# An attention and feed-forward block on one core: the input kept in copy, narrower sums, GpSimd's order around the norm roots, and another queue for the identity

**Trace summary.** One profiled execution on the slowest core, in us unless ns is written; L12 is line 12 of the kernel. 1 busy time (PEld: TensorE's weight loads), 2 busy tenths in 40 slices (PEclk: granted clock), 3 DMA queues, 4 the chain that ended last, 5 costly groups with the idle time before them and its releaser, 6 DMA issues. The chain is left out here.

```text
span 320.5 us, 7458 instructions
## 1 busy us (share of the span) xinstructions
PE 307.9 (96%) x2805; PEld 281.4 (88%) x2805; DVE 198.1 (62%) x400; ACT 190.8 (60%) x533; POOL 183.4 (57%) x226
## 2 busy tenths in 40 slices
PE   7899998999999799999999999999999999999996
PEld 3677887879889798997999998998999999999995
DVE  2768859866888666867866556867855332333332
ACT  2585898887876326567664415567665325766630
POOL 3478999685959611455558611364558513566650
PEclk9999999999999999999999999999999999999999
DMA  5827275565434301131131401122132303233001
GB/s 140 275 42 232 66 191 165 139 205 132 135 120 122 98 2 65 35 93 64 44 99 44 122 2 65 35 77 65 60 98 70 95 2 100 66 99 95 5 0 65
DMA packets 30705, 29.12 MB, mean 91 GB/s; under 512 B 13008, under 2 KB 19536, under 8 KB 30672
## 3 DMA queue, kind: packets, MB, share of 16 engines
q1 hardware_dynamic: 29584, 28.54, 31.0%
q10 hardware_dynamic: 1088, 0.13, 0.3%
HBM read 26.56 MB, written 2.10 MB: 89 GB/s over the span
## 5 line engine op out<-in xcount | busy, mean ns | idle before, releaser
L536 PE MATMUL f_ps<-xn_hi,w_hi 128*128 128x256 f32 x448 | 128.2, 287 | 3.3 <-issue 1.7
L537 PE MATMUL f_ps<-xn_hi,w_lo 128*128 128x256 f32 x448 | 124.6, 279 | 0.0
L1019 POOL TENSOR_TENSOR w_lo<-w_raw,w_hi 128x512 fp32r<-128x512 f32 x78 | 100.3, 1293 | 35.1 <-DVE w_hi L763 34.6
L539 PE MATMUL f_ps<-xn_lo,w_hi 128*128 128x256 f32 x432 | 120.4, 279 | 0.0
L890 ACT ACTIVATE w_raw<-w_raw,scl 128x128 f32<-128x128 f32 x344 | 107.2, 390 | 1.0 <-DMA w_raw<-w_dram 1.0
L536 PEld LDWEIGHTS f_ps<-xn_hi,w_hi 128*128 128x128 f32 x448 | 84.1, 188 | 11.1 <-issue 10.2
L537 PEld LDWEIGHTS f_ps<-xn_hi,w_lo 128*128 128x128 f32 x448 | 84.3, 188 | 0.0
L539 PEld LDWEIGHTS f_ps<-xn_lo,w_hi 128*128 128x128 f32 x432 | 81.2, 188 | 0.0
L1051 POOL TENSOR_TENSOR h_lo<-h,h_hi 128x256 fp32r<-128x256 f32 x56 | 41.4, 739 | 66.5 <-ACT h_hi L927 64.4
L740 DVE SCALAR_TENSOR_TENSOR tg<-th,f_ps 128x256 f32<-128x256 f32 x56 | 23.5, 419 | 72.4 <-ACT th L918 72.3
L918 ACT ACTIVATE th<-f_ps 128x256 f32<-128x256 f32 x56 | 21.1, 378 | 50.2 <-PE f_ps L539 45.9
(11 more groups left out here) (137 smaller groups left out, 398.2 us busy)
## 6 DMA issues: line engine op xcount, KB each, us to landing
w_raw<-w_dram SPq DMA_DIRECT2D x87, 256.0 KB, 2.7
xs<-xr_dram SPq DMA_DIRECT2D x8, 256.0 KB, 4.2
out_dram<-xs SPq DMA_DIRECT2D x6, 256.0 KB, 2.3
kt<-kd_dram SPq DMA_DIRECT2D x28, 32.0 KB, 2.7
out_dram<-xs SPq DMA_DIRECT2D x4, 128.0 KB, 1.9
vp<-vd_dram SPq DMA_DIRECT2D x16, 16.0 KB, 2.5
e<-sel_dram SPq DMA_DIRECT2D x2, 64.0 KB, 2.7
e<-mask_dram SPq DMA_DIRECT2D x1, 128.0 KB, 3.9
```

Of the source, the lines that this page charges most:

```text
L536: pe.matmul(dst, w_hi[:, ring, kind, o, :], xn_hi[:, b % 2, o, :], start=(o == 0), stop=False)
L537: pe.matmul(dst, w_lo[:, ring, kind, o, :], xn_hi[:, b % 2, o, :], start=False, stop=False)
L539: last = pe.matmul(dst, w_hi[:, ring, kind, o, :], xn_lo[:, b % 2, o, :], start=False, stop=(o == OCTS - 1))
L1019: pool.tensor_tensor(w_lo[:, slot, kind, :, :], w_raw[:, kind, k % RAW, :, :], w_hi[:, slot, kind, :, :].bitcast(F32), ALU.subtract).then_ ...
```

**Starting point.**

- median of 3 runs (lowest to highest): 322.36 us (321.85 to 322.84)
- the profiled execution, its own time: 322.62 us
- its span in the profile: 320.5 us
- TensorE busy (matmuls): 307.9 us, 96%
- VectorE busy: 198.1 us, 62%
- ScalarE busy: 190.8 us, 60%
- GpSimd busy: 183.4 us, 57%
- granted TensorE clock: 1.00 of full speed in all stretches asked for

**Computes.**

```python
def block(x, ctx, mask, w1, s1, w3, s3, w2, s2):
    x = x + xattn(layernorm(x), ctx, ctx, mask)   # softmax(q k^T / 4 + mask) v
    n = layernorm(x)
    return x + (silu(n @ deq(w1, s1).T) * (n @ deq(w3, s3).T)) @ deq(w2, s2).T
```

**Modification.** Six edits. The identity is fetched through ScalarE's DMA queue, and the input is first in the sync engine's. ScalarE copies the first sequence's turned input from PSUM into a free part of `xs` (`keep`) and later back into PSUM (`bring_again`), where TensorE adds the turned attention to it; before, TensorE turned the input a second time. The softmax sums of the first sequence use patterns of 40 columns (`ones_q`) so that the sums of eight heads' octets lie in 128 columns, not 512. GpSimd takes one early weight piece after the second norm's roots that it took ahead of them, and one after the third's. In the steps GpSimd adds the attention ahead of the low part of the hidden values, and takes a slot's weight pieces ahead of the norm roots. The third sequence's first norm turns back in slot 42 (`SLOTS`), not 41.

```diff
-NORM_AT = {..., (2, 0): (36, 41), ...}
+NORM_AT = {..., (2, 0): (36, SLOTS), ...}
+        ones_q = th[:, 0:OCTS * 40].rearrange("p (o x) -> p o x", x=40)
 # sync
-            sp.dma_start(sel_raw[:, HALVES, :], sel[:, HALVES, :]).then_inc(in_ident, 16)
             load_x(0)
...
+                    if k == 5:
+                        sp.wait_ge(x_again, 2)
                     load_x((k + 3) // 4)
 # tensor: half_sums
-                sums = half_out(j)[1][:, i * S:(i + 1) * S]
-                for r in range(4):
-                    last = pe.matmul(sums[32 * r:32 * r + 32, :], ones_p[...], weights[:, r, :], start=True, stop=True, ...)
+                sums = half_out(j)[1][:, 0:TILE]
+                patterns = ones_q[:, :, :].rearrange("p o x -> p (o x)")
+                for o in range(2):
+                    for r in range(4):
+                        last = pe.matmul(sums[32 * r:32 * r + 32, :], patterns[:, 32 * (2 * i + o):32 * (2 * i + o + 1)],
+                                         weights[:, r, o * TILE:(o + 1) * TILE], start=(i == 0 and o == 0),
+                                         stop=(i == 1 and o == 1), skip_group_check=True)
 # tensor: the stream's turn for the second norm
-            def sum_turn_input(j):
-                for o in range(OCTS):
-                    last = pe.matmul(t_bank(0, 1, j, True)[...], xs[:, o, tokens(0, j)], ident[:, :], start=(o == 0), stop=False, ...)
-                last.then_inc(xs_read, 1)
-            def sum_turn_attention(j):
+            def sum_turn(j):
+                pe.wait_ge(x_again, j + 1)
                 pe.wait_ge(a_done, 2 * j + 2)
 # vector: normalise, half_weigh
+                else:
+                    dve.wait_ge(x_kept, k + 1)
...
-                link(dve.transpose(blocks, sums.rearrange("p (a c) -> p a c", c=32)))
-                link(dve.reciprocal(inv[:, :, :], blocks.rearrange("p a (w d) -> p a w d", w=2)[:, :, :, 0]))
+                link(dve.transpose(blocks, sums[:, 0:TILE].rearrange("p (a c) -> p a c", c=32)))
+                link(dve.reciprocal(inv[:, :, :].rearrange("p (o a) w -> p o a w", o=OCTS),
+                                    blocks.rearrange("p a (o z) -> p o a z", z=8)[:, :, :, 0:2]))
 # scalar
+            def keep(j):
+                act.wait_ge(ln_stat, j + 1)
+                act.activation(kept(j), t_bank(0, 0, j).rearrange(...), ACT.Copy).then_inc(x_kept, 1)
+            def bring_again(j):
+                if j == 0:
+                    act.wait_ge(x_kept, 2)
+                    act.wait_ge(e_done, 4)
+                act.activation(t_bank(0, 1, j, True).rearrange(...), kept(j), ACT.Copy).then_inc(x_again, 1)
...
+            act.dma_start(sel_raw[:, HALVES, :], sel[:, HALVES, :]).then_inc(in_ident, 16)
...
+            keep(0)
+            keep(1)
             first_half(0, 0)
...
-            early(5, 6, 7, 8)
+            early(5)
+            bring_again(0)
+            bring_again(1)
+            early(6, 7, 8)
 # gpsimd
             def attention(slot):
...
-                if slot - 1 in TURN:
-                    roots_of(*TURN[slot - 1])
...
                 for third in range(3):
+                    if n < STEPS - CHUNKS:
+                        attention(3 * n + third)
                     if third == 1 and n > 0:
                         low_hidden(n - 1)
-                    if n < STEPS - CHUNKS:
-                        attention(3 * n + third)
                     for k, kind in PIECES.get(3 * n + third - 2, []):
                         low(k, kind)
+                    if 3 * n + third - 1 in TURN:
+                        roots_of(*TURN[3 * n + third - 1])
...
-            for m in range(7):
+            for m in range(6):
                 early(m)
             root_of(2)
             root_of(3)
-            for m in range(7, EARLY):
-                early(m)
+            early(6)
+            early(7)
             roots_of(1, 0)
+            early(8)
```

More of the change, by code:

```diff
@@ L107 @@
 VALUE = {at + 5: q for q, at in OCTET_AT.items()}
-NORM_AT = {(1, 0): (None, 4), (1, 1): (35, 39), (2, 0): (36, 41), (2, 1): (SLOTS + 30, SLOTS + 35),
+NORM_AT = {(1, 0): (None, 4), (1, 1): (35, 39), (2, 0): (36, SLOTS), (2, 1): (SLOTS + 30, SLOTS + 35),
            (3, 0): (SLOTS + 32, SLOTS + 38), (3, 1): (2 * SLOTS + 30, 2 * SLOTS + 35)}
@@ L221, in build @@
         xn_lo_done = sem("xn_lo_done")
-        xs_read = sem("xs_read")
+        x_kept = sem("x_kept")
+        x_again = sem("x_again")
         tok_done = sem("tok_done")
@@ L275, in y_bank, with kept @@
             return s_ps[:, o, 0:S] if b == B - 1 else y_ps[:, o // 2, o % 2 * S:(o % 2 + 1) * S]
+        def kept(j):
+            return xs[:, :, 2 * S + j * TILE:2 * S + (j + 1) * TILE]
         def tokens(b, j):
@@ L445, in half_sums @@
                 weights = half_exp(j, i)[1]
-                sums = half_out(j)[1][:, i * S:(i + 1) * S]
-                for r in range(4):
-                    last = pe.matmul(sums[32 * r:32 * r + 32, :], ones_p[:, :, :].rearrange("p w d -> p (w d)"), weights[:, r, :],
-                                     start=True, stop=True, skip_group_check=True)
+                sums = half_out(j)[1][:, 0:TILE]
[5 more added lines that the diff above has]
+                                         stop=(i == 1 and o == 1), skip_group_check=True)
                 if i == 1:
@@ L462, in half_values @@
                 last.then_inc(v_done, 1)
-            def sum_turn_input(j):
-                for o in range(OCTS):
-                    last = pe.matmul(t_bank(0, 1, j, True)[:, o * P:(o + 1) * P], xs[:, o, tokens(0, j)], ident[:, :],
-                                     start=(o == 0), stop=False, skip_group_check=True)
-                last.then_inc(xs_read, 1)
-            def sum_turn_attention(j):
+            def sum_turn(j):
+                pe.wait_ge(x_again, j + 1)
                 pe.wait_ge(a_done, 2 * j + 2)
@@ L622, in _ @@
             for j in range(2):
-                sum_turn_input(j)
-                sum_turn_attention(j)
+                sum_turn(j)
             for j in range(2):
@@ L690, in half_weigh @@
                 values, sums = half_out(j)
-                blocks = xn[:, 2 * j:2 * j + 2, :].rearrange("p o s -> p (o s)").rearrange("p (a c) -> p a c", c=32)
+                blocks = xn[:, 2 * j:2 * j + 2, :].rearrange("p o s -> p (o s)")[:, 0:TILE].rearrange("p (a c) -> p a c", c=32)
                 inverse = x_tok[:, j, :]
                 dve.wait_ge(sums_done, j + 1)
-                link(dve.transpose(blocks, sums.rearrange("p (a c) -> p a c", c=32)))
-                link(dve.reciprocal(inv[:, :, :], blocks.rearrange("p a (w d) -> p a w d", w=2)[:, :, :, 0]))
+                link(dve.transpose(blocks, sums[:, 0:TILE].rearrange("p (a c) -> p a c", c=32)))
+                link(dve.reciprocal(inv[:, :, :].rearrange("p (o a) w -> p o a w", o=OCTS),
+                                    blocks.rearrange("p a (o z) -> p o a z", z=8)[:, :, :, 0:2]))
                 link(dve.transpose(inverse.rearrange("p (a w d) -> p a w d", w=2, d=16),
@@ L811, in _ @@
             normalise(0, 0, 1)
-            dve.wait_ge(const_pool, 8)
+            dve.wait_ge(const_pool, 11)
             token_maxima(0)
@@ L859, in exponent @@
                 act.activation(e[:, q % EXPS, :, :], e[:, q % EXPS, :, :], ACT.Exp, scale=SCALE).then_inc(e_done, 1)
+            def keep(j):
+                act.wait_ge(ln_stat, j + 1)
+                act.activation(kept(j), t_bank(0, 0, j).rearrange("p (o t) -> p o t", o=OCTS), ACT.Copy).then_inc(x_kept, 1)
+            def bring_again(j):
+                if j == 0:
+                    act.wait_ge(x_kept, 2)
+                    act.wait_ge(e_done, 4)
+                act.activation(t_bank(0, 1, j, True).rearrange("p (o t) -> p o t", o=OCTS), kept(j), ACT.Copy).then_inc(x_again, 1)
             def half_exponent(j, i):
@@ L1011, in half_add @@
                 pool.wait_ge(x_turned, j + 1)
-                pool.wait_ge(xs_read, j + 1)
                 stream = xs[:, :, tokens(0, j)]
@@ L1067, in _ @@
             pool.memset(tops[:, :, :, :, :], 0.0).then_inc(const_pool, 1)
+            pool.memset(ones_q[:, :, :], 0.0).then_inc(const_pool, 1)
+            pool.wait_ge(const_pool, 5)
             pool.memset(ones_p[0:64, 0, :], 1.0).then_inc(const_pool, 1)
             pool.memset(ones_p[0:64, 1, :], 0.0).then_inc(const_pool, 1)
-            pool.wait_ge(const_pool, 6)
+            pool.memset(ones_q[0:64, :, 0:1], 1.0).then_inc(const_pool, 1)
+            pool.wait_ge(const_pool, 8)
             pool.memset(ones_p[64:128, 0, :], 0.0).then_inc(const_pool, 1)
             pool.memset(ones_p[64:128, 1, :], 1.0).then_inc(const_pool, 1)
-            pool.wait_ge(const_pool, 8)
+            pool.memset(ones_q[64:128, :, 1:2], 1.0).then_inc(const_pool, 1)
+            pool.wait_ge(const_pool, 11)
             pool.wait_ge(pick_done, 1)
```

**Estimate beforehand.** The prediction took the prologue chain to the first feed-forward matmul and TensorE's 1.66 us wait at 107.94 us as bounds. Gains of 0.3 + 0.8 + 1.5 = 2.6 us gave 322.4 to 319.7 us, range 318.6 to 321.5.

**After the run.** The kernel now needs 0.99% less time.

| | before | changed |
|---|---|---|
| median (lowest to highest), us | 322.37 (321.85 to 322.84), 4 runs | 319.26 (318.82 to 319.29), 4 runs |
| ratio, 95% interval | | 0.9901, 0.9883 to 0.9918 |
| profiled execution, its own time / span, us | 322.62 / 320.5 | 319.26 / 317.2 |
| TensorE, VectorE, ScalarE, GpSimd busy, us | 307.9, 198.1, 190.8, 183.4 | 305.5, 197.3, 193.4, 183.3 |

What follows compares the result with a forecast made beforehand.

Steps and rivals of the forecast that it cites:

- The weight piece ahead of the roots: At TensorE's 1.66 us wait at 107.94 us: low part ready about 2 us earlier, gaining 1.5 us.
- The narrower sums: Prologue, VectorE's chain to the next norm: two softmax-sum transposes shrink from 512 to 128 elements a partition, gaining 0.8 us.
- Taking the input's turns off TensorE adds little: Prologue: little gain, since the second input turn ended just as the attention it waits for was ready; no size given.
- The input first in the queue: Prologue start: input starts up to 0.45 us earlier but shares DMA engines with the identity; 0.3 us counted.
- The slower way: After GpSimd idles until the second norm's roots: TensorE waits twice for 1.9 us weight pieces, near 323.6 us; slower's chance 0.05.

**Why the prediction came out right in sum, and where its steps failed.**

The main cause of the gain is the order of GpSimd's work in the steps: about 1.9 of the 3.1 us. Before, TensorE waited 1.66 us for the low part of a weight piece, which GpSimd formed only after a pair of norm roots. With that order, and the later slot of the third sequence's norm, put alone into the kernel before, it took 320.83 us, a ratio of 0.9942 or 1.9 us less; with the roots alone put ahead of the pieces again in the changed kernel, it took 321.09 us: a wait of 1.13 us came back at that place and the ratio went from 0.9901 to 0.9949. The Trainium skill's page "PSUM — Partial Sum Buffer", section "Engine vs sequencer instructions", says that GpSimd's queue is strictly first in, first out; the trace agrees: the piece's rounded weights were there, and it ran only when the roots were done, 2.15 us after they began.

The forecast sum came out near in part by luck: the prologue gave 0.87 us where 1.1 were counted (0.3 and 0.8), the order 1.93 where 1.5 were, and 0.52 us came in a place that was not in the sum.

Point by point:

- **The weight piece ahead of the roots, 1.5 us: right, a little too small.** The hidden half behind it starts 1.93 us earlier than the prologue accounts for. The weight wait of 1.66 us is gone, and so is a wait for the attention's add (0.52 us idle; the turn behind it starts 0.67 us later with the add put back); a wait of 0.38 us for the normalised tokens is new, since their roots now run later. The add's earlier place, which the forecast left out, gives nothing by itself: with it alone undone the kernel took 319.46 us (ratio 0.9902), and the 0.38 us wait had gone instead.
- **The narrower sums, 0.8 us: the size was right, the reason half.** The forecast took the two shorter transposes of the softmax sums as enough. They fell from 0.72 us to 0.32, and VectorE's chain from the first of them to the second norm's statistics from 6.43 us to 5.69.
- **"Taking the input's turns off TensorE adds little": this step failed.** It was read from the trace of the kernel before, in which TensorE's second turn of the input ended just as the attention was ready (27.92 and 27.83 us). Once the attention is ready 0.9 us earlier, that turn ends last. With the narrow sums but no kept input that chain of VectorE took 6.36 us, with the kept input but wide sums 6.49, with neither 6.43, with both 5.69. Neither edit gives more than 0.07 us alone; together they give 0.74.
- **The input first in the queue, 0.3 us: not confirmed, and no gain was resolved.** Its second half was turned 0.67 us earlier (5.90 to 5.23), but the first half no earlier (4.38 in both traces, behind TensorE's seven warm-up matmuls), and GpSimd takes the first root and the mask ahead of the second root, so the second half's normalised tokens came only 0.13 us earlier (9.97 to 9.84). With the identity back in the sync queue the kernel took 319.15 us, no longer than the changed one; executions of one kernel differ by 0.5 us, so a few tenths are not excluded.
- **The slower way did not come about.** It was that GpSimd, idle until the second norm's roots, forms its next weight pieces later and TensorE waits for them twice. GpSimd did idle ahead of these roots (1.33 and 0.84 us), and its pieces moved back, but from 34 to 95 us the waits of TensorE are those of before: the longest is 0.8 us, on VectorE's hidden values, in both.
- **What the forecast did not have at all: half a microsecond in the last pass.** A step there takes 4.20 us instead of 4.24, some 0.52 us over 13 steps, in code that the change does not touch. The eight traces split cleanly: 4.24 us in the three kernels that turn the input twice on TensorE, 4.20 in the five that keep a copy. So it goes with the kept input; why is open, and was not tried. One rival is untested: the kept input takes 16 matmuls out of TensorE's program and the narrower sums put 32 in, so what counts could be where the last pass's instructions stand in that program, and not the copy. With the kept input alone undone the kernel took 319.87 us, and 0.59 of the 0.73 us that its profiled execution lost was lost there. The 0.52 us was not in the sum, and is as large as the difference between 2.6 us forecast and 3.1 measured.

The three shares, 0.87 us of prologue, 1.93 of the step order and 0.52 of the last pass, add up to 3.32 us; the two profiled spans differ by 3.3.

**What to carry to other kernels.**

In an engine's program, put what a saturated engine waits for ahead of what has a slot to spare, and check what the delayed work uncovers: here 0.38 of 2.2 us came back as a new wait. When two chains meet at one point and end within 0.1 us of each other, shortening either alone gives nothing; judge such edits together, and read a wait that is "just covered" as the next limit. A transfer that lands earlier is worth only what the engines between it and the path let through.

**What was not expected of the hardware.**

The spacing of matmuls in the last pass is not a constant of the matmul: starts were 117.8 ns apart in three of these kernels and 116.7 ns in five (4.24 us and 4.20 us for 36 matmuls), with the same instructions in that pass and a granted clock of 1.00 in the windows of all traces that were read there. TensorE's matmuls also begin at half of their later rate, and the moment at which the rate doubles differs between executions, though all began their warm-up matmuls at 1.42 us: those of the input's turn stand 213 ns apart in the changed kernel, 107 ns apart from the first one at 4.32 us with the input turned twice again, and half rate lasted beyond 8.35 us with the identity back in the sync queue. The profile gives the granted clock as 1.00 in the stretches asked for there, so it does not show whether this is the lower clock level. So two kernels with one prologue can enter the feed-forward 0.24 us apart, and an effect of 0.1 us in the prologue is read from the length of a chain that lies behind the doubling, not from when it ends.
